# Projections for later groups behind the next tile's transposes, on TensorE and in ScalarE's copies

## The chip, the cores and the metric

One core of a Trainium2 chip runs the kernel. Its engines work side by side, each through its own list of instructions in order: TensorE (PE in the rows, PEld its weight loads), VectorE (DVE), ScalarE (ACT), GpSimd (POOL) and SyncE (SP), which only issues transfers. They wait for each other by semaphores. The metric is the device time of one execution in microseconds (us), as the median of several runs.

## The reference, cut to what matters

The input x has 32 batches of 256 rows with 512 features, the context the same shape. The mask lets only the last 64 context rows of each batch take part in the path that runs here.

```python
x = x + attention(layernorm(x), ctx, ctx)      # 16 heads of 32, projections Wq, Wk, Wv, Wo of 512x512
#   scores = q k^T / sqrt(32), masked; softmax; times v; times Wo
x = x + experts(layernorm(x))                  # one of 8 matrices of 512x512 per position, chosen by
                                               # the position alone, plus its bias
```

Every large product is made from high and low halves of its fp32 inputs, in three products: high by high, high by low and low by high.

## The kernel before, in words

**Tiles and groups.** The attention works on 64 tiles of 128 rows of x. Two batches are a group of four tiles; there are 16 groups, and `g, q = divmod(t, 4)` gives a tile's group g and its place q in it. The loops are unrolled: each engine's function (`short_tensor`, `short_scalar`, `short_vector`, `short_gpsimd`, `short_sync`) has a `tiles()` that writes out its list for t = 0 to 63. Nothing plans the order; it is as written. A prologue before `tiles()` loads and splits the weights, finds the experts and makes the first scores. After the attention, 70 blocks of rows go through the expert matrices (the second stage of the profile).

**TensorE's list for tile t**, with the short names that the text below uses:

- T(t), `transpose_p` (products of line 1544): 8 transposes of the tile's normalised exponentials into the two banks of pT. It waits for GpSimd's normalising (line 1078, `p_ready`).
- O(t-1), `project_o` (line 1467, output pA): 12 products of the attention output of the tile before with Wo. It waits for the low half of that output from VectorE (line 1332).
- S(t+2), `scores` (line 1533): 16 products for the tile after next; from tile 57 on they stand ahead of O.
- W(t), `weigh_v` (line 1556): 16 products of the transposed exponentials with the values. It waits for ScalarE's copies of T out of pT (line 1189).
- P(t), projections for later groups (line 1467, output pS; 12 products each): with q=0 the parts Q1 and Q2 of the next group's queries, with q=1 Q3, with q=2 the next group's values V and the keys K of the group after it, with q=3 the transposes of those keys (line 1493, 4 of them) and Q0 of that later group. They share the two banks of `pS[:, 1]`; `free_bank` waits until ScalarE has copied out what the bank held.

So the list runs T, O, S, W, P, T, O, S, W, P. T and O in it belong to neighbouring tiles: between W(t) and O(t) stand P(t) and T(t+1).

**ScalarE's list for tile t.** `pt_copy` (line 1189) brings T(t) out of pT; with q=1 or 2 it makes the high halves of context or x for the group after next; `ot_high` (line 1194) makes the high half of W(t)'s result; `exps` (line 1184) the exponentials of tile t+2; then the copies of P(t) (lines 1154 to 1178; the copies of transposed keys, line 1164, stand ahead of `exps`), and `y_normalise` (line 1200).

**The way of one tile's scores.** S(t) is masked, reduced and shifted by VectorE (lines 1308, 1313, 1317), goes through `exps` on ScalarE, is summed and inverted by VectorE (lines 1323 to 1328) and normalised by GpSimd (line 1078); then T(t) may start. GpSimd also makes, with q=2, the four low halves of x for the group after next (line 1038), the bias of each tile (line 1063) and the small statistics (lines 1045 to 1058). In the prologue it splits Wo (line 1097) right ahead of the normalising of tile 1.

**Around it.** SyncE loads x, context and masks and stores each tile. In tile 59 it waits for the last K, Q and V and issues the loads of the first five expert matrices into the space that the attention's buffers leave. None of its order is written in the functions that the diff touches.

Of the kernel before, what the change touches and what calls it, by code (L numbers as in the profile page):

```python
# [157 lines left out]
def kernel_program(nc, x, x_t, ctx_t, mask, pad, wq, wk, wv, wo, sigs_t, wf, bf, ident_d, choose_d, slots_d, place_d, pe_t, out):  # L158
# [6 lines left out]
    with top:  # L165
# [153 lines left out]
        def expert_high(act, t):  # L319
            act.wait_ge(wf_loaded[t], 16)  # L320
            act.copy(part_of(t, 0), part_of(t, 1).bitcast(F32)).then_inc(wf_hi_ready, 1)
# [815 lines left out]
        def short_scalar(act, h):  # L1137
            def bank(b):
                return pS[:, 1, b * 512:(b + 1) * 512]
# [12 lines left out]
            def k_copy(g):  # L1152
                act.wait_ge(k_done, g + 1)
                act.copy(h.k_sb[:], bank(0)).then_inc(q_drained[0], 1)

            def kt_copy(g):
                if g == 0:
                    act.wait_ge(zeroed, 4)
                act.wait_ge(kt_done, g + 1)
                for j in range(HG):  # L1160
                    r = slice(j * DH, (j + 1) * DH)
                    src = pS[r, 1, 512:1024].rearrange("p (c s k) -> p c s k", c=KC, s=2)
                    for s in range(2):
                        ins = act.copy(h.kd[r, g % 2, s, :, (j % 2) * BK:(j % 2 + 1) * BK], src[:, :, s, :])
                ins.then_inc(q_drained[1], 1)

            def v_copy(g):
                act.wait_ge(v_done, g + 1)
                src = bank(1).rearrange("p (r e c) -> p r e c", r=H // 2, e=2)
                for s in range(2):  # L1170
                    for e in range(2):
                        ins = act.copy(h.vd[e * BK:(e + 1) * BK, g % 2, s, :, e * DH:(e + 1) * DH],
                                       src[s * BK:(s + 1) * BK, :, e, :])
                ins.then_inc(q_drained[1], 1)

            def q_copy(g, m):
                act.wait_ge(q_done, KC * g + m + 1)
                act.copy(h.qt[:, g % 2, m, :], bank(m % 2)).then_inc(q_drained[m % 2], 1)

            def exps(t):  # L1180
                act.wait_ge(shifted, t + 1)
                act.wait_ge(scale_ready, t + 1)
                p = h.s_sb[:, t % h.c, :]
                act.activation(p, p, ACT.Exp, scale=h.rstd[:, t % h.c, 2:3]).then_inc(exp_ready, 1)  # L1184

            def pt_copy(t):
                for b in range(2):
                    act.wait_ge(pt_done, 2 * t + b + 1)
                    act.copy(h.pt[:, 4 * b:4 * b + 4, :].rearrange("p r n -> p (r n)"), pT[:, b, :]).then_inc(p_copied, 1)
# [45 lines left out]
            kt_copy(1)  # L1235
            q_copy(1, 0)

            def tiles():
                for t in range(h.tiles):
                    g, q = divmod(t, h.c)  # L1240
                    pt_copy(t)
                    if t == 0:
                        exps(1)
                    if t == h.tiles - 2:
                        expert_high(act, 0)
                    if t == h.tiles - 1:
                        expert_high(act, 2)
                    if q == 1 and g + 2 < h.groups:
                        ctx_high(g + 2)
                    if q == 2 and g + 2 < h.groups:  # L1250
                        xt_high(g + 2)
                    ot_high(t)
                    if q == 3 and g + 2 < h.groups:
                        kt_copy(g + 2)
                    if t + 2 < h.tiles:
                        exps(t + 2)
                    if q == 0 and g + 1 < h.groups:
                        q_copy(g + 1, 1)
                        q_copy(g + 1, 2)
                    if q == 1 and g + 1 < h.groups:  # L1260
                        q_copy(g + 1, 3)
                    if q == 2 and g + 1 < h.groups:
                        v_copy(g + 1)
                    if q == 2 and g + 2 < h.groups:
                        k_copy(g + 2)
                    if q == 3 and g + 2 < h.groups:
                        q_copy(g + 2, 0)
                    if t >= 2:
                        y_normalise(t - 2)
                    if t == h.tiles - 2:  # L1270
                        expert_high(act, 1)
                y_normalise(h.tiles - 2)
                expert_high(act, 4)
                y_normalise(h.tiles - 1)
                for t in (5, 6, 7, 3):
                    expert_high(act, t)
# [186 lines left out]
        def short_tensor(pe, h):  # L1463
# [11 lines left out]
            def keys(part, g, k):  # L1475
                return part[:, g % 2, k].rearrange("p s k -> p (s k)")

            def project_k(g):
                pe.wait_ge(ctx_lo_ready, g + 1)
                dst = free_bank(0, 3 * g)  # L1480
                for k in range(KC):
                    if g == 0:
                        pe.wait_ge(w_lo_ready["k"], k + 1)
                    mm = three(dst, (keys(h.ctx_hi, g, k), keys(h.ctx_lo, g, k)), (w_hi["k"][:, k, :], w_lo["k"][:, k, :]), k)
                mm.then_inc(k_done, 1)

            def transpose_k(g):
                dst = free_bank(1, 4 * g)
                pe.wait_ge(q_drained[0], 3 * g + 1)
                if g == 0:  # L1490
                    pe.wait_ge(ident_loaded, 16)
                for m in range(KC):
                    mm = pe.transpose(dst[:, m * P:(m + 1) * P], h.k_sb[:, m * P:(m + 1) * P], ident[:])  # L1493
                mm.then_inc(kt_done, 1)

            def project_q(g, m):
                if g > 0:
                    pe.wait_ge(xt_lo_ready, KC * (g + 1))
                dst = free_bank(m % 2, (3 * g + 1, 4 * g + 1, 3 * g + 2, 4 * g + 2)[m])
                for k in range(KC):  # L1500
                    if g == 0 and m == 0:
                        pe.wait_ge(xt_lo_ready, k + 1)
                        pe.wait_ge(w_lo_ready["q"], k + 1)
                    mm = three(dst, (w_hi["q"][:, k, m * P:(m + 1) * P], w_lo["q"][:, k, m * P:(m + 1) * P]),
                               (h.xt_hi[:, k, :], h.xt_lo[:, k, :]), k)
                mm.then_inc(q_done, 1)

            def project_v(g):
                dst = free_bank(1, 4 * g + 3)
                if g == 0:  # L1510
                    pe.wait_ge(w_lo_ready["v"], 1)
                for k in range(KC):
                    mm = three(dst, (keys(h.ctx_hi, g, k), keys(h.ctx_lo, g, k)), (w_hi["v"][:, k, :], w_lo["v"][:, k, :]), k)
                mm.then_inc(v_done, 1)
# [23 lines left out]
            def transpose_p(t):  # L1538
                pe.wait_ge(p_ready, t + 1)
                for b in range(2):  # L1540
                    wait(pe, p_copied, 2 * (t - 1) + b + 1)
                    for r in range(4):
                        k = 4 * b + r
                        mm = pe.transpose(pT[:, b, r * P:(r + 1) * P], h.s_sb[:, t % h.c, k * P:(k + 1) * P], ident[:])  # L1544
                    mm.then_inc(pt_done, 1)
# [59 lines left out]
            transpose_k(1)  # L1605
            project_q(1, 0)

            def tiles():
                for t in range(h.tiles):
                    g, q = divmod(t, h.c)  # L1610
                    transpose_p(t)
                    if h.scores_first(t):
                        scores(t + 2)
                    if t > 0:
                        project_o(t - 1)
                    if h.scores_late(t):
                        scores(t + 2)
                    weigh_v(t)
                    if q == 0 and g + 1 < h.groups:
                        project_q(g + 1, 1)  # L1620
                        project_q(g + 1, 2)
                    if q == 1 and g + 1 < h.groups:
                        project_q(g + 1, 3)
                    if q == 2 and g + 1 < h.groups:
                        project_v(g + 1)
                    if q == 2 and g + 2 < h.groups:
                        project_k(g + 2)
                    if q == 3 and g + 2 < h.groups:
                        transpose_k(g + 2)
                        project_q(g + 2, 0)  # L1630
                project_o(h.tiles - 1)

            return tiles
# [281 lines left out]
```

## Time and profile before

| | |
|---|---|
| median of three runs | 936.44 us (935.46 to 937.79) |
| the profiled execution, its own time | 938.13 us |
| its span | 936.2 us |
| TensorE matmul busy | 872.8 us, 93% of the span |
| VectorE, GpSimd, ScalarE busy | 694.7, 634.0 and 433.8 us |
| chain that ended last, by engine | TensorE 90%, VectorE 3%, DMA 2%, GpSimd 2% |
| attention stage, about | 35 to 690 us; TensorE busy 100 of 100 us from 300 to 400 |
| expert stage, about | 705 us to the end |

The profile shows one execution on the chip. Busy shares are of the span. A matmul's record overlaps the next one's, since matmuls are pipelined; the distance from start to start tells how long a run of them takes.
### The profile page before, as it was taken

What the parts mean: (1) busy time and instruction counts of PE and PEld (TensorE: products, weight loads), DVE (VectorE), ACT (ScalarE), POOL (GpSimd) and SP (SyncE); (2) the same over time, 40 slices, a digit from 0 to 9 for tenths busy, and PEclk for the clock granted to TensorE, in tenths of its full rate; (3) what the DMA queues carried; (4) which work ended last, traced back from release to release, by engine and by line L of the source; (5) the groups of instructions that cost most, each with busy time, mean ns of one, the idle gap of its engine ahead of it and who ended that gap; (6) DMA issues with size and microseconds to landing.
All of it is one profiled execution on the core that took longest, in us unless ns stands there. A gap on an engine that the chain in (4) does not pass through costs nothing.

```text
span 936.2 us, 16943 instructions
## 1 busy us (share of the span) xinstructions
PE 872.8 (93%) x5430; PEld 701.4 (75%) x5431; DVE 694.7 (74%) x1021; ACT 433.8 (46%) x762; POOL 634.0 (68%) x833
## 2 busy tenths in 40 slices
PE   5999999999999999999999999999927988889887
PEld 4778888888888888888888888887625766677665
DVE  5878887887887788788778878887757666656664
ACT  5555565565556457555645745554561211111211
POOL 3687668676776867677685767765674666667664
PEclk9999999999999999999999999999967999999999
DMA  9512343424334342433434253321886778877883
GB/s 348 182 35 77 117 127 98 129 68 150 98 105 130 99 125 69 157 85 113 136 91 126 69 159 90 104 87 63 304 246 195 243 235 244 246 239 241 246 252 121
DMA packets 123123, 141.59 MB, mean 151 GB/s; under 512 B 16128, under 2 KB 89376, under 8 KB 120992
## 3 DMA queue, kind: packets, MB, share of 16 engines
q1 hardware_dynamic: 111296, 104.69, 36.1%
q0 software_dynamic: 11360, 35.66, 11.8%
q8 instruction: 42, 0.69, 0.3%
q14 instruction: 41, 0.34, 0.1%
q10 hardware_dynamic: 384, 0.21, 0.1%
HBM read 90.18 MB, written 51.90 MB: 152 GB/s over the span
## 4 chain that ended last, share of the span: by engine, by line
PE 90%; DVE 3%; DMA 2%; POOL 2%; issue 1%; SPq 1%; ACT 0%; DVEq 0%; POOLq 0%; ACTq 0%
PE pS L1467 29%; PE pA L1758 21%; PE pA L1467 18%; PE pS L1533 7%; PE pA L1556 7%; PE pT L1544 6%; DMA x_scratch<-y_normal 1%; DVE y L1722 1%; PE pS L1493 1%; POOL wf_hl L327 1%; POOL y_biased L1063 1%; DVE wf_hl L327 1%; DMA xq<-x_scratch 0%; DMA wk_raw<-in_wk 0%; PE pT L1580 0%
## 5 line engine op out<-in xcount | busy, mean ns | idle before, releaser
L1758 PE MATMUL pA<-wf_hl,x_hi 128*128 x560 | 144.0, 400 | 41.2 <-DVE y L1722 21.4
L1758 PEld LDWEIGHTS pA<-wf_hl,x_hi 128*128 128x128 f32 x560 | 106.0, 192 | 70.8 <-issue 49.9
L1699 ACT CAST x_hi<-x2t 128x512 fp32r<-128x512 f32 x70 | 43.5, 621 | 180.0 <-PE pA L1758 113.2
L1184 ACT ACTIVATE s<-s,rstd 128x1024 f32<-128x1024 f32 x64 | 73.7, 1152 | 112.0 <-DVE s L1317 111.6
L1078 POOL TENSOR_TENSOR s<-s,row 128x1024 f32<-128x1024 f32 x64 | 121.7, 1902 | 5.1 <-DVE row L1328 5.1
L1680 POOL DMA_INDIRECT out_dram<-y,scatter_rows x70 | 78.1, 1115 | 63.5 <-DVE y L1722 48.7
L1054 POOL TENSOR_SCALAR y_mom<-y_mom 128x1 f32<-128x1 f32 x64 | 13.9, 218 | 148.5 <-DVE y_mom L1348 147.1
L1467 PE MATMUL pA<-wo_hi,ot_hi 128*128 128x512 f32 x256 | 107.5, 420 | 3.2 <-DVE ot_lo L1332 3.1
L1467 PE MATMUL pS<-xt_hi,wq_hi 128*128 128x512 f32 x256 | 106.2, 415 | 2.3 <-DVE wq_lo L1368 2.3
L1194 ACT CAST ot_hi<-pA 128x512 fp32r<-128x512 f32 x64 | 37.6, 588 | 145.7 <-PE pA L1556 145.6
L1467 PE MATMUL pA<-wo_hi,ot_lo 128*128 128x512 f32 x256 | 102.1, 399 | 0.0
L1467 PE MATMUL pA<-wo_lo,ot_hi 128*128 128x512 f32 x256 | 101.9, 398 | 0.0
L1467 PE MATMUL pS<-xt_lo,wq_hi 128*128 128x512 f32 x256 | 101.3, 396 | 0.0
L1467 PE MATMUL pS<-xt_hi,wq_lo 128*128 128x512 f32 x256 | 101.1, 395 | 0.0
L1038 POOL TENSOR_TENSOR xt_lo<-xt_raw,xt_hi 128x512 fp32r<-128x512 f32 x64 | 94.4, 1505 | 8.2 <-ACT xt_hi L1150 8.2
L1340 DVE TENSOR_TENSOR y<-pA,x 128x512 f32<-128x512 f32 x64 | 43.5, 680 | 70.7 <-PE pA L1467 70.2
L1722 DVE TENSOR_TENSOR y<-pA,yg 128x512 f32<-128x512 f32 x70 | 47.4, 678 | 58.3 <-PE pA L1758 54.1
L1308 DVE TENSOR_TENSOR s<-pS,bias 128x1024 f32<-128x1024 f32 x57 | 69.7, 1223 | 27.9 <-PE pS L1533 27.9
L1674 POOL DMA_INDIRECT yg<-y_scratch,gather_rows x70 | 72.1, 1030 | 25.2 <-issue 16.5
L1317 DVE SCALAR_TENSOR_TENSOR s<-row,s 128x1024 f32<-128x1024 f32 x57 | 81.8, 1435 | 1.9
L1533 PEld LDWEIGHTS pS<-kd,qt 64*128 64x128 f32 x1024 | 62.1, 187 | 23.2 <-issue 23.2
L1063 POOL TENSOR_TENSOR y_biased<-y,bias_at 128x512 f32<-128x512 f32 x64 | 77.1, 1205 | 2.6 <-DMA x_scratch<-y_normal 2.6
(131 smaller groups left out, 1974.2 us busy)
## 6 DMA issues: line engine op xcount, KB each, us to landing
xq<-x_scratch SPq DMA_DIRECT2D x280, 64.0 KB
xt_raw<-in_x_t SPq DMA_DIRECT2D x16, 1024.0 KB, 6.8
x<-in_x SPq DMA_DIRECT2D x64, 256.0 KB, 3.3
y_scratch<-y_biased SPq DMA_DIRECT2D x64, 256.0 KB, 2.1
x_scratch<-y_normal SPq DMA_DIRECT2D x64, 256.0 KB, 2.8
wf_hl<-in_wf SPq DMA_DIRECT2D x8, 1024.0 KB, 9.2
ctx_raw<-in_ctx_t SPq DMA_DIRECT2D x32, 128.0 KB, 2.9
mask_early<-in_mask SPq DMA_DIRECT2D x1, 1536.0 KB, 11.4
```

The source lines that it names most:

```text
L1038: pool.tensor_tensor(h.xt_lo[:, k, :], h.xt_raw[:, k, :], h.xt_hi[:, k, :].bitcast(F32), ALU.subtract)\
L1063: pool.tensor_tensor(y_biased[:, t % 2, :], y_sb[:, t % 2, 0:DM], bias_at[:, t % 2, :], ALU.add)\
L1078: pool.tensor_tensor(p, p, h.row[:, t % h.c, 3, :].unsqueeze(2).broadcast_to([P, H, BK]), ALU.mult)\
L1184: act.activation(p, p, ACT.Exp, scale=h.rstd[:, t % h.c, 2:3]).then_inc(exp_ready, 1)
L1308: dve.tensor_tensor(h.s_sb[:, t % h.c, :].rearrange("p (h k) -> p h k", h=H), pS[:, 0, :].rearrange("p (h k) -> p h k", h=H), h.bias[:, t ...
L1317: dve.scalar_tensor_tensor(p, h.row[:, t % h.c, 0, :].unsqueeze(2).broadcast_to([P, H, BK]), FLOOR, p, ALU.max, ALU.subtract).then_inc(shi ...
L1467: mm = pe.matmul(dst, lhs[a], rhs[b], start=(k == 0 and n == 0), stop=(k == KC - 1 and n == 2))
L1533: mm = pe.matmul(pS[:, 0, g2 * 512 + m * P:g2 * 512 + (m + 1) * P], h.qt[half, g % 2, m, q * P:(q + 1) * P], h.kd[half, g % 2, q // 2, m, ...
L1556: mm = pe.matmul(pA[e * 64:(e + 1) * 64, 0, m * P:(m + 1) * P], h.vd[:, g % 2, q // 2, 2 * m + e, :], h.pt[:, 2 * m + e, :], start=True, s ...
L1674: pool.indirect_dma_start(yg[:, r, :], None, y_rows, bass.IndirectOffsetOnAxis(ap=gather_rows[:, j:j + 1], axis=0))\
L1680: pool.indirect_dma_start(out, bass.IndirectOffsetOnAxis(ap=scatter_rows[:, j:j + 1], axis=0), y2[:, j % 3, :], None, bounds_check=last_ro ...
L1758: return pe.matmul(pA[:, r % 2, :], rows[:, r % 2, c * P:(c + 1) * P], w, start=first, stop=last)
```

## The change

On TensorE the projections move from the end of tile t to tile t+1, behind its T: the list becomes T(t), P(t-1), O(t-1), S(t+2), W(t). On ScalarE the copies of P(t-1) move to tile t as well, right behind `pt_copy(t)` and ahead of the high halves and of `ot_high(t)`; those of transposed keys no longer stand ahead of `exps`. Which projections are made, for which group, and into which bank is as before, and so are the waits inside them. VectorE's, GpSimd's and SyncE's lists are unchanged.

```diff
@@ short_scalar @@
+            def copy_some(g, q):
+                if q == 0 and g + 1 < h.groups:
+                    q_copy(g + 1, 1)
+                    q_copy(g + 1, 2)
+                if q == 1 and g + 1 < h.groups:
+                    q_copy(g + 1, 3)
+                if q == 2 and g + 1 < h.groups:
+                    v_copy(g + 1)
+                if q == 2 and g + 2 < h.groups:
+                    k_copy(g + 2)
+                if q == 3 and g + 2 < h.groups:
+                    kt_copy(g + 2)
+                    q_copy(g + 2, 0)
+
             def tiles():
                 for t in range(h.tiles):
                     g, q = divmod(t, h.c)
                     pt_copy(t)
                     if t == 0:
                         exps(1)
+                    if t > 0:
+                        copy_some(*divmod(t - 1, h.c))
...
                     ot_high(t)
-                    if q == 3 and g + 2 < h.groups:
-                        kt_copy(g + 2)
                     if t + 2 < h.tiles:
                         exps(t + 2)
-                    if q == 0 and g + 1 < h.groups:
-                        q_copy(g + 1, 1)
-                        q_copy(g + 1, 2)
...
@@ short_tensor @@
+            def project_some(g, q):
+                if q == 0 and g + 1 < h.groups:
+                    project_q(g + 1, 1)
+                    project_q(g + 1, 2)
+                if q == 1 and g + 1 < h.groups:
+                    project_q(g + 1, 3)
+                if q == 2 and g + 1 < h.groups:
+                    project_v(g + 1)
+                if q == 2 and g + 2 < h.groups:
+                    project_k(g + 2)
+                if q == 3 and g + 2 < h.groups:
+                    transpose_k(g + 2)
+                    project_q(g + 2, 0)
+
             def tiles():
                 for t in range(h.tiles):
-                    g, q = divmod(t, h.c)
                     transpose_p(t)
+                    if t > 0:
+                        project_some(*divmod(t - 1, h.c))
                     if h.scores_first(t):
                         scores(t + 2)
...
                     weigh_v(t)
-                    if q == 0 and g + 1 < h.groups:
-                        project_q(g + 1, 1)
-                        project_q(g + 1, 2)
...
                 project_o(h.tiles - 1)
```

## Rows read from the trace of the kernel before

**Rows 1.** Waits of TensorE, 60 to 640 us: total, times, longest.

```profile
PE pA L1467 <- DVE ot_lo L1332: 0.2, 1, 0.2
```

**Rows 2.** Timeline of TensorE in one group: start, length, instruction.

```profile
301.65 1.04 PE L1544 MATMUL pT<-ident,s 128*128 128x128 f32 x8
...
305.41 1.16 PE L1533 MATMUL pS<-kd,qt 64*128 64x128 f32 x16
306.50 1.09 PE L1556 MATMUL pA<-pt,vd 128*64 128x128 f32 x16
307.53 0.50 PE L1467 MATMUL pS<-xt_hi,wq_hi 128*128 128x512 f32 x1
...
310.40 1.03 PE L1544 MATMUL pT<-ident,s 128*128 128x128 f32 x8
311.21 0.47 PE L1467 MATMUL pA<-wo_hi,ot_hi 128*128 128x512 f32 x1
...
314.17 1.16 PE L1533 MATMUL pS<-kd,qt 64*128 64x128 f32 x16
...
327.77 0.66 PE L1493 MATMUL pS<-ident,k 128*128 128x128 f32 x4
...
331.01 1.03 PE L1544 MATMUL pT<-ident,s 128*128 128x128 f32 x8
...
336.89 0.50 PE L1467 MATMUL pS<-xt_hi,wq_hi 128*128 128x512 f32 x1
...
342.51 1.04 PE L1544 MATMUL pT<-ident,s 128*128 128x128 f32 x8
```

**Rows 3.** Timeline of GpSimd in the same group: normalising and low halves of x.

```profile
304.68 1.90 POOL L1078 TENSOR_TENSOR s<-s,row 128x1024 f32<-128x1024 f32 x1
...
314.52 1.90 POOL L1078 TENSOR_TENSOR s<-s,row 128x1024 f32<-128x1024 f32 x1
316.38 6.03 POOL L1038 TENSOR_TENSOR xt_lo<-xt_raw,xt_hi 128x512 fp32r<-128x512 f32 x4
...
326.19 1.90 POOL L1078 TENSOR_TENSOR s<-s,row 128x1024 f32<-128x1024 f32 x1
...
334.74 1.90 POOL L1078 TENSOR_TENSOR s<-s,row 128x1024 f32<-128x1024 f32 x1
```

**Rows 4.** Timeline of TensorE at the first tiles: Q1, T(1), O(0).

```profile
50.60 0.50 PE L1467 MATMUL pS<-xt_hi,wq_hi 128*128 128x512 f32 x1
...
56.20 1.03 PE L1544 MATMUL pT<-ident,s 128*128 128x128 f32 x8
56.98 0.48 PE L1467 MATMUL pA<-wo_hi,ot_hi 128*128 128x512 f32 x1
```

**Rows 5.** Timeline of GpSimd at the first tiles: normalising of tile 1.

```profile
53.07 1.90 POOL L1078 TENSOR_TENSOR s<-s,row 128x1024 f32<-128x1024 f32 x1
```

**Rows 6.** Timeline of GpSimd near the attention's end: normalising of tile 61.

```profile
658.74 1.90 POOL L1078 TENSOR_TENSOR s<-s,row 128x1024 f32<-128x1024 f32 x1
```

**Rows 7.** Timeline of TensorE at the same place: T(61), next instruction.

```profile
660.69 1.09 PE L1544 MATMUL pT<-ident,s 128*128 128x128 f32 x8
661.54 0.71 PE L1528 MATMUL pS<-bias,ident_r 128*128 128x512 f32 x2
```

**Rows 8.** Timeline of TensorE: first products after two idle stretches.

```profile
20.61 0.76 PE L1467 MATMUL pS<-xt_hi,wq_hi 128*128 128x512 f32 x1 [2.32 <-DVE wq_lo L1368]
...
716.17 3.59 PE L1758 MATMUL pA<-wf_hl,x_hi 128*128 x8 [2.40 <-DVE wf_hl L327]
719.59 1.09 PE L1758 MATMUL pA<-wf_hl,x_lo 128*128 x4
```

**Rows 9.** Windows: length, busy time of each engine, granted clock, DMA share, GB/s.

```profile
24.00:26.00 2.00, 2.00 (x6) 1.51 (x6) 1.97 (x2) 1.42 (x1) 1.82 (x3) 0.50 1.07 449
```

**Rows 10.** Timeline of ScalarE in the same group: copies of transposed keys.

```profile
328.47 2.57 ACT L1164 COPY kd<-pS 32x256 f32<-32x256 f32 x8
```

**Rows 11.** Line 1038, low halves of x: shortest, median, longest in ns.

```profile
L1038 POOL TENSOR_TENSOR xt_lo<-xt_raw,xt_hi x64: 1270/1290/2285, 13.7 to 607.0; 128x512 fp32r<-128x512 f32 x64
```

More of the change, by code:

```diff
@@ L1252, in tiles @@
                     ot_high(t)
-                    if q == 3 and g + 2 < h.groups:
-                        kt_copy(g + 2)
                     if t + 2 < h.tiles:
                         exps(t + 2)
-                    if q == 0 and g + 1 < h.groups:
-                        q_copy(g + 1, 1)
-                        q_copy(g + 1, 2)
[L1260 to L1267, printed above, removed]
                     if t >= 2:
@@ L1618, in tiles @@
                     weigh_v(t)
-                    if q == 0 and g + 1 < h.groups:
-                        project_q(g + 1, 1)
-                        project_q(g + 1, 2)
[L1622 to L1630, printed above, removed]
                 project_o(h.tiles - 1)
```

## The prediction

> **What bounds the kernel now.** I read the page's busy shares and its chain first: TensorE is busy 93% of the span and holds nearly the whole chain (the table above). Then the waits of TensorE in the attention stage: from 60 to 640 us it waited once, for 0.2 us [rows 1]. So the stage lasts as long as TensorE's own work, and a new order can only help by making that work shorter, or harm by opening a gap. Next TensorE's timeline over one group: by the starts, T takes 0.81, O 2.96, S 1.09, W 1.03, and P is 2.87 for Q3 alone, 3.24 for the key transposes with Q0 and 5.62 for Q1 with Q2; I count V with K, the same 24 products, alike. From a T of q=1 to the next is 40.86 [rows 2]. Last GpSimd's rows on the normalising that releases T: it ends at 306.58, 316.42, 328.09 and 336.64, while those T start at 310.40, 321.90 (not shown; 310.40 plus 0.81, 2.96, 1.09, 1.03 and 5.62 is 321.91), 331.01 and 342.51 [rows 2, 3]. The room of 3 to 6 us is P: TensorE projects while ScalarE, VectorE and GpSimd make the next exponentials. The change moves exactly that cover behind the T that it covered.
>
> **The start.** After W(0) P(0) runs from 50.60 and T(1) starts at 56.20 [rows 4]. T(1) needs the normalising of tile 1, which runs on GpSimd from 53.07 for 1.90, behind work that the change doesn't touch [rows 5]; so it is ready at 54.97. What the release costs stands in the tail, where no projections are left and T follows W as it will everywhere: a normalising that ends at 658.74 + 1.90 = 660.64 let T start at 660.69, 0.05 later, and that T took 0.85 to the next start [rows 6, 7]. In the new order TensorE is empty from 50.60 to 55.02; then T(1) takes 0.85, P(0) as now 5.60 (56.20 - 50.60), and O(0) starts at 61.47 in place of 56.98 [rows 4]: 4.49 later. An O without a switch in front of it is shorter: of 5.62 the first twelve products take 2.87 and the second twelve 2.75, so a switch is worth 0.12, and an O behind P takes 2.84. At S(3) the loss is 4.37; nothing behind it has idle time to give back.
>
> To this comes the clock. Two idle stretches elsewhere show it: after 2.32 idle the products from 20.61 on run slow and the granted clock is still 0.50, the lower level of 1.2 GHz, up to 26.00; after 2.40 idle eight products from 716.17 take 3.42, where twelve at full clock take 2.75, or 1.83 for eight [rows 8, 9]. A stop of 4.4 is longer than both. What it costs: 3.42 - 1.83 = 1.6 by the second, half of 26.00 - 20.61 = 2.7 by the first, nothing if the clock stays. Both rows are equally near; I take their middle, 2.1, and keep 0 to 2.7.
> The Trainium skill, "TensorE: Matmul & The Clock Gate", Part 1 under "What's actually happening", says that the default state is the throttled one and that activity releases it, which speaks against a change that opens a stop in the middle of dense work; the granted 0.50 up to 26.00 us agrees. By that rule the sum below is 9.7, without it 7.6.
>
> **The groups.** In each tile one switch goes: now W to P and T to O both cost one, after it only T to P. T grows from 0.81 to 0.85, O shrinks to 2.84 (bounds 2.75, as if it led on to a like product, and 2.96, as now). Were nothing late, a group would be 4 x (0.85 + 2.84 + 1.09 + 1.03) + 2.87 + 5.62 + 3.24 + 5.62 = 40.59, 0.27 less than now. But two of four T would be late. O and S keep their place (T and P in front of them only swap), and with them VectorE and GpSimd; T alone moves forward by its P. For q=3 W ends at 314.17 + 1.09 + 1.03 = 316.29 and the data come at 316.42 + 0.05; for q=0 W ends at 327.77 and the data come at 328.09 + 0.05. For q=1 (336.89 against 336.64) and q=2 (307.53 against 306.58) they are in time [rows 2, 3].
> These waits come back in every group, since each hangs on a chain that the change doesn't shorten. I follow one group along what ends last. From T(q=3) to T(q=0) GpSimd is never idle: normalising, the four low halves of x (6.03), bias, statistics, normalising, together 328.09 - 316.42 = 11.67. From T(q=0) to T(q=1) TensorE: 0.85 + 3.24 + 2.84 + 1.09 + 1.03 = 9.05. From T(q=1) to the scores of the next q=3: 0.85 + 5.62 + 2.84 = 9.31. From these scores through masking, exponential, sum and normalising to T(q=3): 316.47 - 305.41 = 11.06, where TensorE alone would take 1.09 + 1.03 + 0.85 + 2.87 + 2.84 + 1.09 + 1.03 = 10.80. Sum 41.09, 0.23 more than 40.86; with O at its bounds 40.91 to 41.33. Fourteen groups lie between S(3) and S(59): 14 x 0.23 = 3.2, bounds 0.7 and 6.6.
>
> **What I cost at nothing.** The copies on ScalarE now stand between the copies of T and the high half of O's input, and wait there for P. The longest set is the eight copies of transposed keys, 2.57 [rows 10]; between the end of P and the end of W lie O, S and W, 2.84 + 1.09 + 1.03 = 4.96, so they end before the high half can start. The exponential is queued behind that half, but waits for VectorE's masking anyway. Uncovered, the copies would cost 2.57 a group, 36 in all. SP's wait for the last V before the expert weights shifts by one T, 0.85, in tile 59, behind the store of tile 57, which comes later still; no DMA is added, and GpSimd's order is untouched. The tail has three tiles with P, each 0.1 better or worse: nothing. What follows the attention starts when it ends.
>
> **Sum.** 4.4 + 2.1 + 3.2 = 9.7 slower. The profiled execution took 938.13 (span 936.2 and 1.9 around it), so it would take 947.8; it lies 1.69 above the median of 936.44. Against the median the forecast is 946.1, rounded to 946.0. Its own bounds: 4.4 + 0 + 0.7 to 4.4 + 2.7 + 6.6, so 941.5 to 950.1.
>
> **Rivals.**
> The clock holds through the stop: 9.7 - 2.1 = 7.6, 944.0. For it: neither row shows a stop in the middle of the dense stage. Against it: both stops that are half as long were followed by half clock.
> The low halves of x get shorter. Their four pieces take 6.03, but the median piece takes 1.29 and the longest 2.29 [rows 3, 11]; one is stretched when VectorE runs beside it. If the new order parts the two, four take 5.16, the GpSimd leg falls to 10.80, and TensorE's own 0.85 + 5.62 + 2.84 + 1.09 + 1.03 = 11.43 takes its place: 0.24 less a group, 3.4 in all, so +6.3 and 942.7. Against it: the scores that feed VectorE keep their distance to the normalising.
> The Trainium skill, "SBUF — State Buffer", "Who interferes with whom", has VectorE and GpSimd share one port pair that one of them holds for a whole instruction; the stretched piece of 2.29 against 1.29 agrees.
> The late T are not late, because the chains shift by a few tenths: groups give back 0.27 each, 3.8 in all; with the start and the clock that is +2.7, 939.1, no change that can be told.
> The other side: the long runs of like products pay more than I think. The place is O behind P; with O at 2.75 and no T late a group takes 40.23, 0.63 less, 8.8 in all. With the start at 4.4 and the clock held it is faster by 4.4, 932.0. It decides from 0.31 a group (4.4 over 14). For it: the switch of 0.12 is real. Against it: both late T must vanish, and the start must stay warm.
> The copies on ScalarE do hold it up, by their full length: 36 on top, 982. Against it: the 4.96 above.
> That the new order doesn't take effect can't be: TensorE's records follow the program's order throughout.
>
> **Chances.** Forecast 0.58, clock holds 0.15, shorter low halves 0.11, T in time 0.09, faster 0.04, ScalarE held 0.03. Less than 0.3% (2.8 us) can't be told from no change here: slower 0.58 + 0.15 + 0.11 + 0.03 = 0.87, same 0.09, faster 0.04. The range is 939.5 to 950.5: the forecast's bounds, the two milder rivals and part of the third.
>
> **What would show it.** Right: one wait of TensorE for the normalising of some 4.4 us near 50 to 55, then products at half clock; in each group two waits of T of some 0.2 to 0.4, at q=3 and q=0, none elsewhere; O of 2.84; a group of 41.0 to 41.2. Wrong: no wait in front of T(1), or P(0) ahead of it; groups under 40.8; TensorE waiting for copies of projections, or ScalarE's high half late.

## The result, and the profile after

The changed kernel takes 949.13 us (median of 7 runs, 947.70 to 952.21) against 936.76 for the kernel before in the same session (8 runs): a ratio of 1.0136 [1.0119, 1.0152]. It is slower by 12.4 us, where the forecast had 9.7; the time lies inside the range, 3.1 above the forecast.

The page of the changed kernel, first its span and busy line, then the chain that ended last by engine:

```profile
span 946.8 us, 16943 instructions
...
PE 871.9 (92%) x5430; PEld 700.9 (74%) x5431; DVE 694.6 (73%) x1021; ACT 431.8 (46%) x762; POOL 633.8 (67%) x833
...
PE 50%; POOL 25%; DVE 12%; issue 5%; SPq 3%; DMA 3%; another core or an unknown queue 0%; ACT 0%; DVEq 0%; POOLq 0%; ACTq 0%
```

The busy line hardly moves: 92% on TensorE, 93% before. The chain does: before, TensorE held nearly all of it, and now GpSimd and VectorE hold 37%. That is how a loop looks that has been closed through several engines: none is much busier, but TensorE now has to stand still until the others are done.

The waits of TensorE for the normalising from 40 to 700 us (total, times, longest) say where:

```profile
PE pT L1547 <- POOL s L1078: 8.6, 17, 4.3
```

T waits for GpSimd seventeen times, once for 4.3; the kernel before has one such wait in that stretch, 0.37 at T(63), which is among the seventeen too. To place the loss I cut each profiled execution at four starts of TensorE: W(0), S(3), S(59), O(63).

| kernel | W(0) to S(3) | S(3) to S(59) | S(59) to O(63) | W(0) to O(63) |
|---|---|---|---|---|
| before | 10.37 | 569.16 | 53.46 | 632.99 |
| after | 17.19 | 574.84 | 53.89 | 645.92 |
| after, run again | 17.40 | 574.81 | 53.93 | 646.14 |

So +6.82 at the start, +5.68 in the groups, +0.43 at the end of the attention, together 12.93. What follows O(63) is equal within 0.13 (253.63 and 253.76). The two spans differ by only 10.6, since W(0) came 2.46 earlier in the profiled execution of the changed kernel (47.12 for 49.58). The change touches nothing ahead of W(0); in the other runs below, it starts anywhere from 46.39 to 49.64, so this is no part of the effect.

**The start.** Timeline of TensorE (start, length, instruction, idle before it), which answers [rows 4]:

```profile
47.12 1.09 PE L1559 MATMUL pA<-pt,vd 128*64 128x128 f32 x16
52.55 1.97 PE L1547 MATMUL pT<-ident,s 128*128 128x128 f32 x8 [4.34 <-POOL s L1078]
54.17 0.78 PE L1470 MATMUL pS<-xt_hi,wq_hi 128*128 128x512 f32 x1
...
57.73 0.43 PE L1470 MATMUL pS<-xt_hi,wq_lo 128*128 128x512 f32 x1
...
61.42 0.39 PE L1470 MATMUL pA<-wo_hi,ot_hi 128*128 128x512 f32 x1
```

And the windows of the same kernel (length, busy time of each engine, granted clock, DMA share, GB/s):

```profile
50.00:55.00 5.00, 2.45 (x10) 2.35 (x11) 4.90 (x7) 1.39 (x2) 4.42 (x5) 0.60 0.01 3
55.00:60.00 5.00, 5.00 (x17) 3.97 (x17) 1.52 (x3) 1.31 (x3) 4.58 (x10) 0.72 0.35 105
```

After W(0) comes an idle stretch of 4.34, then T(1) takes 1.62 to the next start, where a T takes 0.85 at full clock, and the products of P(0) step by about 0.43 up to 57.73; the granted clock is 0.60 and 0.72 of full, a mix of the level of 1.2 GHz and that of 2.4 GHz. From W(0) to S(3): 5.43 to T(1), 1.62, 7.25 for P(0), 2.89 for O(0).

**The groups.** Timeline of TensorE in one group of the changed kernel, which answers [rows 2]:

```profile
302.63 1.09 PE L1547 MATMUL pT<-ident,s 128*128 128x128 f32 x8
...
309.05 0.39 PE L1470 MATMUL pA<-wo_hi,ot_hi 128*128 128x512 f32 x1
...
311.94 1.16 PE L1536 MATMUL pS<-kd,qt 64*128 64x128 f32 x16
...
314.05 1.09 PE L1547 MATMUL pT<-ident,s 128*128 128x128 f32 x8
...
317.74 0.46 PE L1470 MATMUL pA<-wo_hi,ot_hi 128*128 128x512 f32 x1
...
320.70 1.16 PE L1536 MATMUL pS<-kd,qt 64*128 64x128 f32 x16
321.79 1.09 PE L1559 MATMUL pA<-pt,vd 128*64 128x128 f32 x16
323.00 1.09 PE L1547 MATMUL pT<-ident,s 128*128 128x128 f32 x8
...
333.39 1.09 PE L1559 MATMUL pA<-pt,vd 128*64 128x128 f32 x16
334.68 1.09 PE L1547 MATMUL pT<-ident,s 128*128 128x128 f32 x8 [0.19 <-POOL s L1078]
335.61 0.60 PE L1496 MATMUL pS<-ident,k 128*128 128x128 f32 x4
...
343.81 1.09 PE L1547 MATMUL pT<-ident,s 128*128 128x128 f32 x8
```

And GpSimd in the same group, which answers [rows 3]:

```profile
321.04 1.90 POOL L1078 TENSOR_TENSOR s<-s,row 128x1024 f32<-128x1024 f32 x1
322.90 6.03 POOL L1038 TENSOR_TENSOR xt_lo<-xt_raw,xt_hi 128x512 fp32r<-128x512 f32 x4
...
332.72 1.90 POOL L1078 TENSOR_TENSOR s<-s,row 128x1024 f32<-128x1024 f32 x1
```

From 302.63 to 343.81 a group takes 41.18, before 40.86. The T steps are 11.42 (q=1 to q=2), 8.95, 11.68 and 9.13. W takes 1.03 [rows 2], so T(q=3) at 323.00 is 0.18 behind the end of W, and T(q=0) at 334.68 is 0.26 behind. Both start 0.06 after GpSimd's normalising ends (322.94 and 334.62). The wait at q=3 carries no bracket: a short gap is seen only by setting starts side by side.

### The profile page after: what moved, and what is told of

It is laid out like the page before. It is cut to its first block, busy times and chain, and to the rows that moved or that the text cites. A ratio compares the mean times of both kernels' runs of the same rounds, so it can differ in the third digit from the quotient of the medians.

```text
span 946.8 us, 16943 instructions
## 1 busy us (share of the span) xinstructions
PE 871.9 (92%) x5430; PEld 700.9 (74%) x5431; DVE 694.6 (73%) x1021; ACT 431.8 (46%) x762; POOL 633.8 (67%) x833
## 4 chain that ended last, share of the span: by engine, by line
PE 50%; POOL 25%; DVE 12%; issue 5%; SPq 3%; DMA 3%; another core or an unknown queue 0%; ACT 0%; DVEq 0%; POOLq 0%; ACTq 0%
PE pA L1764 16%; PE pS L1470 14%; PE pA L1470 10%; POOL xt_lo L1038 9%; POOL s L1078 6%; PE pS L1536 4%; PE pT L1547 4%; SPq L1666 3%; POOL y_biased L1063 2%; DVE s L1311 2%; DVE row L1316 2%; DVE s L1320 2%; PE pA L1559 2%; POOL y L1056 2%; POOL rstd L1047 2%
## 5 line engine op out<-in xcount | busy, mean ns | idle before, releaser
L1470 PE MATMUL pA<-wo_hi,ot_hi 128*128 128x512 f32 x256 | 103.4, 404 | 2.9 <-DVE ot_lo L1335 2.9
L1547 PE MATMUL pT<-ident,s 128*128 128x128 f32 x512 | 70.8, 282 | 10.3 <-POOL s L1078 8.6
```

Source lines behind the costliest of these rows:

```text
L1470: mm = pe.matmul(dst, lhs[a], rhs[b], start=(k == 0 and n == 0), stop=(k == KC - 1 and n == 2))
```

## The experiments

These nine kernels were timed in later sessions, each beside the kernel before on the same chip, where that takes 939 to 940; so each is given as a ratio to it.

| kernel | us | ratio to before | W(0) to S(3) | S(3) to S(59) | S(59) to O(63) | W(0) to O(63) |
|---|---|---|---|---|---|---|
| after, run again | 951.46 | 1.0122 [1.0102, 1.0142] | 17.40 | 574.81 | 53.93 | 646.14 |
| start kept | 945.74 | 1.0058 [1.0039, 1.0078] | 10.38 | 575.73 | 53.79 | 639.90 |
| ScalarE's move alone | 941.79 | 1.0017 [1.0003, 1.0032] | 10.73 | 569.51 | 55.61 | 635.85 |
| TensorE's move alone | 955.60 | 1.0158 [1.0130, 1.0186] | 17.42 | 574.96 | 54.16 | 646.54 |
| normalising first at q=3 | 947.61 | 1.0089 [1.0058, 1.0119] | 16.87 | 571.08 | 54.03 | 641.98 |
| sums and normalising first | 944.39 | 1.0049 [1.0030, 1.0067] | 15.97 | 567.72 | 54.43 | 638.12 |
| stop filled | 950.54 | 1.0119 [1.0098, 1.0140] | 15.27 | 574.46 | 54.70 | 644.43 |
| both cures | 936.88 | 0.9972 [0.9958, 0.9986] | 10.37 | 567.68 | 52.94 | 630.99 |
| before, with its sums first | 938.46 | 0.9991 [0.9979, 1.0003] | 10.38 | 569.23 | 53.18 | 632.79 |

**The changed kernel again**, on the chip of the stop filled, both cures and the kernel before with its sums first.

> The changed kernel itself, on the same chip as the three runs beside it, as their base: 1.0136 times the kernel before, as measured, so some 12.5 us above it.

1.0122 [1.0102, 1.0142]: the loss is there again, with the same three parts.

**P(0) kept in its old place.** Only tile 0 projects behind its W as before.

```diff
-                    if t > 0:
+                    if t > 1:
                         project_some(*divmod(t - 1, h.c))
 ...
                     weigh_v(t)
+                    if t == 0:
+                        project_some(*divmod(t, h.c))
```

(ScalarE's copies of tile 0 likewise, behind its exponential.)

> The changed kernel, but the projections of tile 0 and their copies stay where they were, ahead of T(1); all later ones stay moved. Theory A (the loss is a stop of TensorE at T(1) with half clock behind it, and late T in the groups): the stop of 4.3 us, the slower T(1) and the 1.7 us that P(0) loses at half clock go, 6.8 in all, and some 942.3 us are left, 5.5 above the kernel before. Rival B (ScalarE's moved copies hold up TensorE in every tile): the start is a small part, and the time stays near 949.

It is 5.8 above the kernel before, where the changed kernel is some 12 above. W(0) to S(3) is 10.38 as before. Not the whole 6.8 comes back: T(2) is now the first without a cover, and waits. Timeline of TensorE of this kernel:

```profile
60.76 1.09 PE L1549 MATMUL pT<-ident,s 128*128 128x128 f32 x8 [1.13 <-POOL s L1078]
```

So the stop and its clock are one part of the loss, about half, and the groups are the other.

**ScalarE's move alone**: the kernel before with the changed kernel's list for ScalarE, TensorE in the old order.

> The kernel before on TensorE, with only ScalarE's copies moved as in the change. Theory A: ScalarE is not what ends last, so 936.8 us as before, within 1. Rival B: most of the loss stands here, 945 or more.

1.0017 [1.0003, 1.0032], 1.8 us. The groups are as before: four T in a row at 300.44, 309.18, 320.68, 329.80 and the next at 341.29, 40.85 in all. By the trace W(0) to O(63) is 2.86 longer than in the kernel before, and the largest part lies in one place near the end. The rows of TensorE and ScalarE in this kernel:

```profile
639.04 0.70 PE L1531 MATMUL pS<-bias,ident_r 128*128 128x512 f32 x2 [1.37 <-issue]
```

```profile
638.23 0.60 ACT L1178 COPY qt<-pS 128x512 f32<-128x512 f32 x1
```

S(60) waits 1.37 for the copy of Q3, which now stands behind the copies of T: it ends at 638.83, and S(60) starts at 639.04. Of the rest, 0.74 is a longer wait of W(63) for the copies of T(63), which differs between executions whatever the order (see the stop filled), and 0.5 lies in the first two tiles, with no cause shown. So the copies do cost something, in one of 64 tiles for certain, and I had costed them at nothing everywhere.

**TensorE's move alone**: the changed kernel with ScalarE's old list.

> The changed kernel on TensorE, with ScalarE's copies in the order of the kernel before (the other half of a2_scalar_only). Theory A: TensorE's move alone makes the stop at T(1), the half clock and the late T; so the time is that of the changed kernel within 1 us, ratio 1.011 to 1.014 to the kernel before, with the 4.3 us wait at T(1) in its trace. Rival B (ScalarE's moved copies are a good part of the loss): 3 us or more less than the changed kernel, ratio under 1.010.

1.0158 [1.0130, 1.0186], W(0) to O(63) 646.54 against 646.14: the waits of TensorE for normalising total 8.5 with 17 cases, as in the changed kernel. The ratio is above the 1.011 to 1.014 that I expected. The attention stage is not where that lies, as the two traces agree there within 0.4; W(0) is 0.42 later (49.64 for 49.22) and what follows O(63) is 1.6 longer (257.9 for 256.3), in lists that the two kernels share. TensorE's order makes the loss; where ScalarE's copies stand neither makes nor cures it, to within what the two overlapping intervals can tell.

**Normalising first at q=3.** GpSimd normalises tile t+1 ahead of the statistics in the one tile that has the low halves of x in front.

```diff
+                    first = q == 3 and t + 1 < h.tiles
+                    if first:
+                        normalise_p(t + 1)
                     if t >= 2:
                         y_rstd(t - 2)
 ...
-                    if t + 1 < h.tiles:
+                    if t + 1 < h.tiles and not first:
                         normalise_p(t + 1)
```

> The changed kernel, and in tiles with q=3 GpSimd normalises for the next T before it makes the statistics, so that the way from one normalising to the next behind the low halves of x is 2.5 us shorter. Theory A: the wait of T at q=0 goes (0.27 a group, 14 groups, and the longer one at tile 8), 4.4 in all, so 944.7; the wait at q=3 stays. Rival C (the groups are longer because TensorE's own list got longer, and the waits only fill what it would lose anyway): 949, no change.

By the ratios, 0.0089 against 0.0122 to 0.0136, some 3 to 4 us come back. T(q=2), T(q=3) and T(q=0) on TensorE in one group of this kernel:

```profile
311.26 1.09 PE L1550 MATMUL pT<-ident,s 128*128 128x128 f32 x8
...
320.21 1.09 PE L1550 MATMUL pT<-ident,s 128*128 128x128 f32 x8
...
331.64 1.09 PE L1550 MATMUL pT<-ident,s 128*128 128x128 f32 x8
```

The step from q=3 to q=0 (320.21 to 331.64) falls from 11.68 to 11.43, the step from q=2 to q=3 stays at 8.95. So the wait at q=0 hung on GpSimd's order, as the leg of 11.67 in the prediction says. The normalising for q=3 keeps its place here, and so does its wait.

**Sums and normalising first.** On GpSimd the normalising of t+1 goes ahead of the statistics of t+2 and the mask's bias in every tile; on VectorE the moments of later tiles go from the end of a tile behind the next row sums.

```diff
# GpSimd
+                    if t + 1 < h.tiles:
+                        normalise_p(t + 1)
                     if t + 2 < h.tiles:
                         rstd(t + 2)
 ...
-                    if t + 1 < h.tiles:
-                        normalise_p(t + 1)
# VectorE
                         row_sums(t + 1)
+                    for u in h.moments_at(t - 1):
+                        moments(u)
 ...
-                    for u in h.moments_at(t):
-                        moments(u)
```

> The changed kernel, and in every tile VectorE makes the row sums before the moments of a later tile, and GpSimd normalises before it makes the later tile's statistics; the work is the same. The normalising then ends about 0.8 us earlier. Theory A: the waits of T at q=3 and q=0 both go, 0.46 a group with 14 groups and some 1.2 at tiles 8 and 57, so 941.4 us; the stop at the start stays. Rival C: no change, 949.

1.0049 [1.0030, 1.0067]: 4.4 above the kernel before, 8.0 less than the changed kernel's distance of 12.4. That this is so near the 4.6 expected has luck in it: by the trace the groups give 7.1 (567.72 for 574.84), and 1.2 more came at the start, where I expected nothing. Waits of TensorE from 60 to 640 in this kernel (the one left is T(8)), and T over most of a group:

```profile
PE pT L1547 <- POOL s L1078: 0.2, 1, 0.2
```

```profile
309.43 1.09 PE L1547 MATMUL pT<-ident,s 128*128 128x128 f32 x8
...
318.19 1.09 PE L1547 MATMUL pT<-ident,s 128*128 128x128 f32 x8
...
329.61 1.09 PE L1547 MATMUL pT<-ident,s 128*128 128x128 f32 x8
...
338.74 1.09 PE L1547 MATMUL pT<-ident,s 128*128 128x128 f32 x8
```

Both waits are gone: steps of 8.76, 11.42, 9.13 and (as from q=1 to q=2) 11.42, 40.73 in all. This is what a group costs in the new order if TensorE alone sets it: 0.13 less than before. The stop at T(1) is still there, 3.97, but T(1) behind it takes 0.85, as at full clock, and P(0) takes 7.18. TensorE at the start of this kernel:

```profile
51.65 1.09 PE L1547 MATMUL pT<-ident,s 128*128 128x128 f32 x8 [3.97 <-POOL s L1078]
52.50 0.51 PE L1470 MATMUL pS<-xt_hi,wq_hi 128*128 128x512 f32 x1
...
59.68 0.39 PE L1470 MATMUL pA<-wo_hi,ot_hi 128*128 128x512 f32 x1
```

The granted clock is 1.00 from 51 to 52 us and 0.50 from 53 to 56, whereas in the changed kernel it is 0.50 from 51 to 57, so from ahead of T(1).

**The stop filled.** Eighteen products that nobody reads, between W(0) and T(1), to keep TensorE at work through the stop.

```diff
                 for t in range(h.tiles):
+                    if t == 1:
+                        for n in range(18):
+                            pe.matmul(pA[:, 1, :], w_hi["q"][:, n % KC, 0:P], h.xt_hi[:, n % KC, :], start=True, stop=True)
                     transpose_p(t)
```

> The changed kernel with 18 products of 128x512 added on TensorE between W(0) and T(1); their result is overwritten and read by nobody. They take some 4.1 us and fill the stop in front of T(1), which starts when it did. Theory A with the clock as a part of its own: T(1) in 0.85 in place of 1.62 and P(0) in 5.6 in place of 7.25, so 2.4 us less than the changed kernel. Rival D (the slow products behind the stop come from something else, such as data that arrive late): no change.

The times can't tell it: 0.9 us less than the changed kernel on the same chip, with intervals of 2 us to either side. The trace can. TensorE and the windows of this kernel:

```profile
47.42 4.39 PE L1629 MATMUL pA<-xt_hi,wq_hi 128*128 128x512 f32 x18
52.34 1.09 PE L1547 MATMUL pT<-ident,s 128*128 128x128 f32 x8 [0.53 <-POOL s L1078]
53.19 0.48 PE L1470 MATMUL pS<-xt_hi,wq_hi 128*128 128x512 f32 x1
...
58.77 0.39 PE L1470 MATMUL pA<-wo_hi,ot_hi 128*128 128x512 f32 x1
```

```profile
50.00:54.00 4.00, 3.47 (x20) 2.67 (x20) 3.93 (x5) 0.60 (x1) 3.73 (x4) 1.00 0.00 0
54.00:58.00 4.00, 4.00 (x19) 3.31 (x18) 2.28 (x5) 2.10 (x4) 3.28 (x9) 1.00 0.36 131
```

The granted clock is 1.00 throughout, T(1) takes 0.85 and P(0) 5.58, together 6.43, where the changed kernel took 1.62 + 7.25 = 8.87. So the half clock after the stop costs 2.4. From W(0) to S(3) 1.9 of it are seen (15.27 for 17.19); the other 0.5 went into a normalising that came later, since T(1) starts 5.95 behind W(0) here and 5.43 in the changed kernel. S(59) to O(63) is 0.8 longer here. All of it is W(63)'s wait for ScalarE's copies of T(63), 2.18 for 1.36: in ScalarE's list they stand behind the normalising of y, which waited for a transfer, 2.85 for 2.04. Over the eleven traces W(63)'s wait runs from 1.2 to 2.4 with no regard to the order, so it is none of the filling's doing.

What the half clock costs differs from one execution to the next. From T(1) to S(3) takes 9.32 with the stop filled. In the five executions with the stop it takes 11.76 (changed), 11.98 (run again), 11.99 (TensorE's move alone), 10.93 (normalising first at q=3) and 10.91 (sums first): 2.4 to 2.7 in three of them, 1.6 in two. A longer stop was not the dearer one: the two cheap ones stood idle for 4.85 and 3.97, the others for 4.33 or 4.34. What sets the two costs apart was not tried.

**Both cures.** Sums and normalising first, and the projections and copies of tiles 0, 57 and 58 in their old place: the condition of the first experiment with `t == 0 or t >= h.tiles - 7` in place of `t == 0`, and tile t+1 taking over P(t) only for 1 < t+1 <= 57.

> The changed kernel with the projections of tile 0 and of tiles 57 and 58, and their copies, where they were before, and with the order of a4_sums_first on VectorE and GpSimd. Theory A: no stop, no half clock, no late T, no wait for the last copy of Q3; a group of 40.73 as in a4_sums_first against 40.86, so 14 x 0.13 = 1.8 us faster than the kernel before, ratio 0.998. Rival C (the longer runs of products give nothing): ratio 1.000 or above.

0.9972 [0.9958, 0.9986]: faster than the kernel before by 2.6 us and than the changed kernel by 14.6. The trace has 2.0 from W(0) to O(63), 1.5 of it in the groups, whose T steps are again 8.76, 11.42 and 9.14. S(60) no longer waits.

**The kernel before with its sums first**: the same order on VectorE and GpSimd, TensorE and ScalarE untouched.

> The kernel before, with the order of a4_sums_first on VectorE and GpSimd alone. Theory A: TensorE waits for none of them in the groups, so a group stays at 40.86 and the ratio at 1.000. A rival to the reading of b1_all (its gain comes from the new order on VectorE and GpSimd, not from TensorE): ratio 0.998 here too.

0.9991 [0.9979, 1.0003], and S(3) to S(59) is 569.23 against 569.16. The earlier sums and normalising bring nothing that can be told where projections cover them: a group takes 40.86 again. The intervals of the last two ratios overlap, so it is the traces that part them. By these, the 1.5 in the groups of the version before it is the new order on TensorE, freed of its waits: the change has a gain, of about 0.1 a group, and as it was made, late T cost it more than that.

## Why the prediction came out as it did

**The start, 4.37: right.** One wait of TensorE for the normalising, 4.34 by its bracket and 4.40 by the starts (52.55 - 47.12 - 1.03, where I had 4.42), with P(0) behind T(1). Keeping P(0) in place takes it away.

**The clock, 2.1: right in kind; its size is not one number.** The changed kernel lost 0.77 in T(1) and 1.65 in P(0), 2.42, and the filled stop shows that it is the clock. I had taken the middle of 1.6 and 2.7, and the five executions with a stop lost 1.6 to 2.7: values near both ends came, and none near the middle. In the dearer ones T(1), the first behind the stop, took twice its time, too; with sums first it was spared. So the 0.3 above the forecast is not a step that failed; executions differ by more than that. The rival in which the clock holds is out in all five. The Trainium skill, "TensorE: Matmul & The Clock Gate", Part 1, "What's actually happening", has the throttled state as the default that activity lifts; the 0.60 after the stop and the 1.00 where the stop was filled agree.

**The groups, 0.23 each: right in which T is late, 0.09 too small in size.** T is late at q=3 and at q=0 and nowhere else in the steady groups, as the prediction had it. Three of the four legs came out within 0.01: 11.68 for 11.67, 9.31 (302.63 to 311.94) for 9.31, 11.06 (311.94 to 323.00) for 11.06. The fourth, from T(q=0) to T(q=1), is 9.13 where I had 9.05. There T stands ahead of the transposes of keys and takes 0.93 (334.68 to 335.61), not 0.85, P takes 3.20, not 3.24, and O 2.89, not 2.84. The step that failed is the worth of a switch. I read 0.12 from the two halves of P. In front of O the first product steps by 0.23 where no switch is left (309.05 to 309.28) and by 0.30 where one is (317.74 to 318.04), so the switch is worth 0.07, and behind the shortest P (Q3 alone, 317.74) it is not saved at all: O takes 2.96 there as before. Hence TensorE alone needs 40.73 a group, as the run with sums first shows, not 40.59: the gain is 0.13, not 0.27. Against the kernel before, by the starts, the four T grow by 0.29 in all where I had 0.16, the four O shrink by 0.24 where I had 0.48, and P, which I left as it was, shrinks by 0.17. The waits of 0.18 and 0.26 then make 41.17, and 41.18 is measured. That 9.31 came out has luck in it: P(q=0) was 5.57 for 5.62, O 2.89 for 2.84. In both legs that TensorE sets alone, 0.05 too little for O meets 0.04 to 0.05 too much for P, which is why a group misses by 0.09 only; the gain that the new order has without late T was forecast at twice its size.

**Nothing at single places: wrong.** I followed one group and multiplied by 14. Three places differ from it, T(8), T(57) and S(60). Rows of TensorE:

```profile
128.78 1.09 PE L1547 MATMUL pT<-ident,s 128*128 128x128 f32 x8 [0.82 <-POOL s L1078]
...
632.72 1.09 PE L1547 MATMUL pT<-ident,s 128*128 128x128 f32 x8 [0.66 <-POOL s L1078]
...
649.49 0.70 PE L1531 MATMUL pS<-bias,ident_r 128*128 128x512 f32 x2 [0.83 <-issue]
```

T(8) waits 0.82, for a copy of positions lies on GpSimd in front of this one normalising (from one normalising to the next 12.32 in place of 11.68):

```profile
123.59 0.68 POOL L453 COPY position_of<-position_rows 1x280 int32<-1x280 int32 x1
```

T(57) waits 0.66, for VectorE has the moments of two tiles, not one, ahead of the row sums:

```profile
626.95 0.66 DVE L1287 BATCH_NORM_STATS2 stat<-x 128x6 f32<-128x512 f32 x1
...
627.82 0.66 DVE L1287 BATCH_NORM_STATS2 stat<-x 128x6 f32<-128x512 f32 x1
...
628.96 1.22 DVE L1326 TENSOR_REDUCE row<-s 128x16 f32<-128x1024 f32 x1 [0.20 <-issue]
```

That the copy and the second moments are the cause is read from these rows. Two runs bear it out in part. Normalising first at q=3 moves nothing on VectorE: T(8) does not wait there, T(57) waits 0.90. Sums first changes both lists: T(57) does not wait, T(8) still 0.23. S(60) waits 0.83: near the end scores stand ahead of O (`scores_first`), and so S(60) comes directly behind P(57), which is Q3, and needs Q3's copy, which ends at 649.28. The profile names no releaser for this wait; ScalarE's move alone made a wait at the same place (1.37), and both cures, with this projection and copy in their old place, have none. ScalarE's row for it:

```profile
648.69 0.59 ACT L1178 COPY qt<-pS 128x512 f32<-128x512 f32 x1 [0.47 <-PE pS L1470]
```

The step that failed is "the tail has three tiles with P, each 0.1 better or worse: nothing", and with it the cover of 4.96 for the copies, in which I counted an O that is not there in the tail. In the groups that cover held, with less to spare than I thought: these copies do not wait for P but start at 340.09, behind an exponential that waited for VectorE, and ScalarE is done with those of the keys and of Q0 only 0.68 before the next W is:

```profile
340.09 2.55 ACT L1164 COPY kd<-pS 32x256 f32<-32x256 f32 x8
342.66 0.59 ACT L1178 COPY qt<-pS 128x512 f32<-128x512 f32 x1
343.93 0.59 ACT L1194 CAST ot_hi<-pA 128x512 fp32r<-128x512 f32 x1 [0.68 <-PE pA L1559]
```

**The sum.** The trace has 12.93 where I had 9.7. The start with its clock gives 0.35 of the difference, no more than its clock differs between executions. The groups give 2.48: 14 x 0.09 = 1.3, 0.66 at T(57), and 0.56 at T(8), which would have waited 0.26 in any case. The last stretch gives 0.43, the 0.83 of S(60) less switches saved there. These make 3.26, the 3.2 that were missing.

**The rivals.** The low halves of x did not get shorter: still 6.03 for four. T was not in time; with the lists of VectorE and GpSimd in another order it is. The faster side fell on both counts on which it rested: the switch is smaller, and the start did not stay warm; but with the waits taken away and the start kept, the same order on TensorE in the groups is faster than the kernel before. A full hold-up of ScalarE did not come.

## What to carry to other kernels

Work that stands between a producer's chain and its consumer may look like a mere place in a queue and yet be the cover of that chain; before it is moved, the ends of the chain are compared with the start that would be, tile by tile, and the list of the other engines is put in an order that fits first. A steady loop gives the size of the loss, but the first tile, the last ones and each tile with an extra entry in any engine's list have to be walked through by themselves. A cover that is missing once in dense work cost here the stop of some 4 us and then 1.6 to 2.7 more of half clock, an amount that one execution does not settle.

## What the runs showed of the hardware that was not expected

Products of one shape do not step alike. In a run of 24 the products of P come down to 0.2273 each (11 steps from 306.09 to 308.59), while those of O, straight behind them and with the same tile sizes, step by 0.2327 (309.05 to 311.61). What sets the two apart was not tried. The ends of both stretches, TensorE in the changed kernel:

```profile
306.09 0.39 PE L1470 MATMUL pS<-xt_hi,wq_lo 128*128 128x512 f32 x1
...
308.59 0.39 PE L1470 MATMUL pS<-xt_lo,wq_hi 128*128 128x512 f32 x1
...
311.61 0.40 PE L1470 MATMUL pA<-wo_hi,ot_lo 128*128 128x512 f32 x1
```

The half clock behind one and the same stop cost 1.6 to 2.7 us, in different executions of kernels with the same list on TensorE (above).

The kernel before takes 936.8 us in the first session and 939 to 940 in the later ones, on three chips, as much apart as the best version is from it, so times were compared as ratios on one chip. The traces place the difference behind O(63): 253.6 and 253.8 in the first session, 255.7 to 257.9 in the nine later traces, with lists that are the same there; W(0) to O(63) agrees (632.79 before with its sums first, 632.99 before). Whether chip or session makes it is not shown.
